# Moving every fourth residual add of the last stage from VectorE to GpSimd

## The chip, the cores and the metric

The kernel runs on the 8 NeuronCores of one Trainium2 chip. Each core takes one batch element, a 4096 x 1024 float32 array, and all weights; the cores don't talk to each other. The metric is the device time of the slowest core in microseconds (us), the median of several runs.

## The reference

The function is two residual blocks over `x` of shape (8, 4096, 1024). The first is a causal running mean between two layer norms, the second a "slot" block whose result is again normalised before it is added:

```python
x = x + _layernorm(_L0_attn_ref(_layernorm(x, axis=-1)), axis=-1)   # wei @ x: causal mean over tokens
x = x + _layernorm(_L0_ffn_ref(_layernorm(x, axis=-1), ...), axis=-1)
...
# end of _L0_ffn_ref: alpha (4096 x 64) routes tokens to 64 slots
slot_values = y @ wvp + bvp                       # 64 x 1024
out = jnp.einsum('bts,bsd->btd', alpha, slot_values)
return out @ wo + bo
```

The change touches only the very last step, for each token row: the product of `alpha` with a 64 x 1024 matrix, the layer norm of that row, and its addition to `x`.

## The kernel before

A core holds its whole `x` in SBUF as `sb_x`, 32 tiles of 128 rows x 1024 columns. The program is written out by hand, engine by engine, with semaphores between the engines; nothing is reordered by a scheduler, so each engine runs its instructions in the order in which the loops emit them. It has four stages: the causal mean (to about 320 us), routing with the gathering of slot inputs (to about 567 us), the small 64-row slot mathematics with its weight transfers (to about 728 us), and the last stage, from 728 us to the end, which the change is about.

In the last stage tiles go in pairs: pair p is tiles 2p and 2p+1, and there are 16 pairs (`NPAIR`). For each tile j:

- TensorE (PE) writes `p_f[j % 4]`, 128 x 1024 float32 in PSUM, from `sb_alphaT` and `sb_sv2` (L1109). Four PSUM buffers exist; tile j may start when the `fn` and the statistics of tile j-4 are through.
- VectorE (DVE) computes batch-norm statistics of `p_f`, two instructions a tile, four a pair (`VBN`, shown at L192), and then `combine` (L213 to L233): eight tiny instructions on 128 x 2 or 128 x 8 elements that turn them into mean and variance for the pair. Two of the eight matter below: the TENSOR_TENSOR `tmp<-bn6x` (128 x 8, second of the eight; called the first small product) and the TENSOR_TENSOR `tmp<-stat` (128 x 2, fifth; called the second small product). Both have both inputs in SBUF.
- ScalarE (ACT) turns the variance into a reciprocal square root with Ln and Exp (`rs5`), and DVE's `p5tail` (a TENSOR_SCALAR and a TENSOR_TENSOR) makes the bias. Since DVE runs `p5tail(pr - 1)` ahead of the statistics of pair pr, the loop pair by pair is serial: statistics, combine, ACT, tail, next statistics.
- ACT then writes the normalised tile to `fnb` (`fn`, an Identity activation of 128 x 1024), one of four buffers. It does so for pair p while DVE works on the statistics of pair p+1.
- The add into `sb_x` is done by GpSimd (POOL, L1171) for tiles with j % 4 != 1, and by DVE (`vadd`, L1122) for the eight tiles with j % 4 == 1. DVE emits the vadd of tile 4k+1 after the tail of pair 2k+1.
- SyncE (SP) sends four tiles at a time, 2 MB, to the output (L1179).

Below, the stretch of pair p is the time from the first statistics instruction of pair p to that of pair p+1. In the stretch of an odd pair (1, 3, 5, ...) ACT writes tiles 4k and 4k+1, so POOL has one add, and the vadd closes the stretch. In the stretch of an even pair (from 2 on) ACT writes tiles 4k+2 and 4k+3, and POOL has two adds. `sX5` counts POOL's adds, `sX5o` counts DVE's.

Of the kernel before, what the change touches and what calls it, by code (L numbers as in the profile page):

```python
# [10 lines left out]
OP = mybir.AluOpType  # L11
# [15 lines left out]
NT = 32  # L27
D = 1024
# [51 lines left out]
def _build(stage, prev=None):  # L80
    V = (prev or {}).get
# [35 lines left out]
    with es:  # L117
# [3 lines left out]
        sb_x = sbt("sb_x", [P, NT * D])  # L121
# [50 lines left out]
        def VTT(out, a, b_, op):  # L172
            return gv.emit([out], [a, b_], lambda: v_.tensor_tensor(out, a, b_, op=op))  # L173

        def VTS(out, a, s1, s2, op0, op1=None):
            ins = [a] + [x for x in (s1, s2) if x is not None and not isinstance(x, float)]
            if op1 is None:
                return gv.emit([out], ins, lambda: v_.tensor_scalar(out, a, s1, None, op0=op0))  # L178
            return gv.emit([out], ins, lambda: v_.tensor_scalar(out, a, s1, s2, op0=op0, op1=op1))
# [11 lines left out]
        def VBN(out, a):  # L191
            return gv.emit([out], [a], lambda: v_.bn_stats(out, a))  # L192
# [10 lines left out]
        def SACT(out, in_, func, bias=0.0, scale=1.0, accum=None):  # L203
            extra = [x for x in (bias, scale) if not isinstance(x, float)]
            outs = [out] + ([accum] if accum is not None else [])
            return gs.emit(outs, [in_] + extra,
                           lambda: s_.activation(out, in_, func, bias=bias, scale=scale,  # L207
                                                 accum_out=accum))

        def SC(k, j, n=1):  # L210
            return stat[:, k * NT + j:k * NT + j + n]

        def combine(km, kv, bn6, pj, n, extra_e2):  # L213
            view = bn6[:].rearrange("p (j g k) -> p j g k", k=3, g=4)[:, pj:pj + n]
            mus = view[:, :, :, 1]
            cvs = view[:, :, :, 2]
            t0 = tmp4[:, 0:4 * n].rearrange("p (j g) -> p j g", g=4)
            a2 = tmp4[:, 16:16 + n]
            b1_ = tmp4[:, 20:20 + n]
            b2_ = tmp4[:, 24:24 + n]  # L220
            b3_ = tmp4[:, 28:28 + n]
            c1_ = tmp4[:, 32:32 + n]
            VRED(SC(km, pj, n), mus, OP.add)
            VTT(t0, mus, mus, OP.mult)
            VRED(a2, cvs, OP.add)
            VRED(b1_, t0, OP.add)
            VTT(b2_, SC(km, pj, n), SC(km, pj, n), OP.mult)
            if extra_e2 is None:
                VTS(b3_, a2, 1.0 / 1024.0, EPS, OP.mult, OP.add)
            else:  # L230
                VSTT(b3_, a2, 1.0 / 1024.0, extra_e2, OP.mult, OP.add)
            VSTT(c1_, b1_, 0.25, b3_, OP.mult, OP.add)
            return VSTT(SC(kv, pj, n), b2_, -1.0 / 16.0, c1_, OP.mult, OP.add)  # L233
# [11 lines left out]
        @blk.sync  # L245
        def _(s):
            s.dma_start(out=c_tri[:], in_=ctri_d).then_inc(semC, 16)
            s.dma_start(out=c_eye[:], in_=ceye_d).then_inc(semC, 16)
            s.dma_start(out=c_e2[:], in_=ce2_d).then_inc(semC, 16)
            s.dma_start(out=c_one[:], in_=cone_d).then_inc(semC, 16)  # L250
            for ch in range(8):
                s.dma_start(out=sb_x[:].rearrange("p (j c) -> p j c", c=D)[:, 4 * ch:4 * ch + 4, :],
                            in_=x_r[:, 4 * ch:4 * ch + 4, :]).then_inc(semX[ch], 16)
# [434 lines left out]
        if stage >= 3:  # L688
# [36 lines left out]
            sX5 = sem("sX5")  # L725
            sX5o = sem("sX5o")
# [365 lines left out]
            fnb = sb4("fnb", [P, 4 * D])  # L1092
# [22 lines left out]
            def _gp_count(m):  # L1115
                return sum(1 for j2 in range(m + 1) if j2 % 4 != 1)

            @blk.vector
            def _(v):
                def vadd(jo):  # L1120
                    v.wait_ge(sSSG, V(("fn", jo), 0))
                    v.tensor_tensor(sb_x[:, jo * D:(jo + 1) * D], fnb[:, (jo % 4) * D:(jo % 4 + 1) * D],  # L1122
                                    sb_x[:, jo * D:(jo + 1) * D], op=OP.add).then_inc(sX5o, 1)

                def p5tail(q):
                    v.wait_ge(sSSG, V(("rs5", q), 0))
                    VTS(tmp4[:, 48:48 + 2], SC(SM_MX, 2 * q, 2), -0.25, None, OP.mult)
                    val["p5", q] = VTT(SC(SM_B1, 2 * q, 2), tmp4[:, 48:48 + 2], SC(SM_S1, 2 * q, 2), OP.mult)

                for pr in range(NPAIR):  # L1130
                    if pr >= 1:
                        p5tail(pr - 1)
                    if pr >= 2 and pr % 2 == 0:
                        vadd(4 * ((pr - 2) // 2) + 1)
                    v.wait_ge(sCS, NT + 2 * pr + 2)
                    for j in (2 * pr, 2 * pr + 1):
                        VBN(bn6x[:, j * 12:j * 12 + 6], p_f[j % 4][:, 0:DH])
                        val["bn5", pr] = VBN(bn6x[:, j * 12 + 6:j * 12 + 12], p_f[j % 4][:, DH:D])
                    val["c5", pr] = combine(SM_MX, SM_VX, bn6x, 2 * pr, 2, None)
                p5tail(NPAIR - 1)  # L1140
                vadd(NT - 3)

            @blk.scalar
            def _(sc):
                if _DBG3:
                    sc.wait_ge(sDBG, 128)
                for j in range(NT + 2):
                    if j % 2 == 0 and j >= 2 and (j - 2) // 2 < NPAIR:
                        pr = (j - 2) // 2
                        sc.wait_ge(sSVG, V(("c5", pr), 0))  # L1150
                        SACT(SC(SM_G1, 2 * pr, 2), SC(SM_VX, 2 * pr, 2), AF.Ln)
                        val["rs5", pr] = SACT(SC(SM_S1, 2 * pr, 2), SC(SM_G1, 2 * pr, 2), AF.Exp, scale=-0.5)
                    if j >= 2 and (j - 2) < NT:
                        jj = j - 2
                        sc.wait_ge(sSVG, V(("p5", jj // 2), 0))
                        if jj >= 4:
                            if jj % 4 == 1:
                                sc.wait_ge(sX5o, (jj - 1) // 4)
                            else:
                                sc.wait_ge(sX5, _gp_count(jj - 4))  # L1160
                        val["fn", jj] = SACT(fnb[:, (jj % 4) * D:(jj % 4 + 1) * D],
                                             p_f[jj % 4][:], AF.Identity,
                                             bias=SC(SM_B1, jj), scale=SC(SM_S1, jj))

            @blk.gpsimd
            def _(g):
                for j in range(NT):
                    if j % 4 == 1:
                        continue
                    g.wait_ge(sSSG, V(("fn", j), 0))  # L1170
                    g.tensor_tensor(sb_x[:, j * D:(j + 1) * D], fnb[:, (j % 4) * D:(j % 4 + 1) * D],  # L1171
                                    sb_x[:, j * D:(j + 1) * D], op=OP.add).then_inc(sX5, 1)

            @blk.sync
            def _(s):
                for gg in range(8):
                    s.wait_ge(sX5, 3 * gg + 3)
                    s.wait_ge(sX5o, gg + 1)
                    s.dma_start(out=out_r[:, 4 * gg:4 * gg + 4, :],  # L1179
                                in_=sb_x[:].rearrange("p (j c) -> p j c", c=D)[:, 4 * gg:4 * gg + 4, :]  # L1180
                                ).then_inc(sOUT, 16)
                s.wait_ge(sOUT, 8 * 16)
# [61 lines left out]
```

## Time and profile before

| what | before |
|---|---|
| median of 2 runs | 855.65 us (855.05 to 856.25) |
| profiled execution, its own time | 854.35 us |
| its span on the slowest core (core 0) | 852.8 us |
| spans of the 8 cores | 846.6 to 852.8 us |
| busy over the span: PE, DVE, ACT, POOL | 355.8, 328.3, 276.0, 144.9 us |
| POOL's adds of the last stage, 24 of them | 55.8 us, mean 2339 ns |
| POOL's idle time before them | 81.2 us |

The span runs from the first to the last instruction of a core; the time of the same execution is 1.55 us longer. Busy shares over the whole span say little here, because the four stages have different limits: the last one is read by itself, with the timeline, in which each row gives the start in us, the duration in us, the engine, the line, the operation and how many equal instructions were merged, and in brackets how long the engine stood idle and for whom.

### The profile page before, as it was taken

The numbers are of one execution on the slowest core, as the hardware profiler recorded it, in microseconds if no ns is written. First come the engines' busy times: TensorE is split into PE (matmuls) and PEld (weight loads), VectorE is DVE, ScalarE is ACT, GpSimd is POOL, SyncE is SP. The second block draws the span as 40 slices with busy tenths as digits, with TensorE's granted clock in tenths as the row PEclk, the third lists the DMA queues.
The fourth block names the chain that finished last, engine by engine and source line by source line (L and its number), as shares of the span: only waits on it lengthen the run. The fifth ranks groups of instructions, "written<-read, shape, count | busy, mean of one in ns | idle before, by whom it ended". The sixth has DMA issues, their size and how long they took to land.

```text
span 852.8 us, 7019 instructions; the slowest of 8 cores (846.6 to 852.8 us)
## 1 busy us (share of the span) xinstructions
PE 355.8 (42%) x1737; PEld 129.2 (15%) x1737; DVE 328.3 (38%) x1057; ACT 276.0 (32%) x344; POOL 144.9 (17%) x83
## 2 busy tenths in 40 slices
PE   0002363453445434878775227642222475422220
PEld 0001010000000002434433123222111111000000
DVE  0004535444452557456521004661020100588883
ACT  0001343434334244665753007750001000333332
POOL 2001242232323240000000002000000000255453
PEclk9999555555555555978986555555555555555555
DMA  7997899999990001000001551013522323042424
GB/s 205 255 280 210 99 124 99 120 101 120 103 117 7 0 1 38 1 1 2 1 1 37 111 111 2 2 37 84 118 68 65 99 71 101 0 187 109 197 99 197
DMA packets 69287, 76.29 MB, mean 89 GB/s; under 512 B 53216, under 2 KB 57312, under 8 KB 68640
## 3 DMA queue, kind: packets, MB, share of 16 engines
q0 software_dynamic: 4800, 22.25, 23.3%
q1 hardware_dynamic: 64448, 53.60, 20.9%
q8 instruction: 15, 0.25, 0.1%
q14 instruction: 24, 0.20, 0.1%
HBM read 68.72 MB, written 36.70 MB: 124 GB/s over the span
## 4 chain that ended last, share of the span: by engine, by line
PE 31%; DVE 28%; DMA 13%; issue 10%; ACT 8%; another core or an unknown queue 8%; DVEq 1%; POOLq 0%; ACTq 0%; POOL 0%; SPq 0%
DVE bn6x L192 11%; PE p_h L564 8%; DVE bn6c L192 5%; DMA whhT<-whh_bf 4%; DMA whhT<-wih_bf 4%; PE pcs L406 4%; DVE tmp L173 4%; PE pcs L414 3%; ACT x1b L207 2%; PE p_si L678 2%; PE ptot L418 2%; PE pcs L410 2%; PE p_xt L594 1%; PE p_gi L801 1%
## 5 line engine op out<-in xcount | busy, mean ns | idle before, releaser
L207 ACT ACTIVATE stat<-stat 128x2 f32<-128x2 f32 (+1 forms) x64 | 13.1, 204 | 277.7 <-DVE stat L184 275.9
L432 POOL TENSOR_TENSOR sb_x<-anb,sb_x 128x1024 f32<-128x1024 f32 x32 | 74.3, 2342 | 163.3 <-ACT anb L207 163.3
L406 PE MATMUL pcs<-x1b,s_tri 128*128 128x512 bf16 x64 | 32.8, 615 | 132.2 <-ACT x1b L207 132.2
L192 DVE BATCH_NORM_STATS2 bn6c<-pcs 128x6 f32<-128x512 f32 x64 | 39.9, 685 | 115.9 <-PE pcs L414 110.8
L192 DVE BATCH_NORM_STATS2 bn6x<-sb_x 128x6 f32<-128x512 f32 x128 | 77.5, 677 | 0.0
L564 PE MATMUL p_h<-x3t,sb_w1a 128*128 128x512 bf16 x256 | 72.2, 452 | 12.2 <-DVE bn6x L192 7.9
L1171 POOL TENSOR_TENSOR sb_x<-fnb,sb_x 128x1024 f32<-128x1024 f32 x24 | 55.8, 2339 | 81.2 <-ACT fnb L207 81.2
L1109 PE MATMUL p_f<-sb_sv,sb_alphaT 64*128 64x512 bf16 x64 | 31.8, 607 | 70.0 <-ACT fnb L207 62.5
L207 ACT ACTIVATE x2bf<-sb_x,stat 128x1024 bf16<-128x1024 f32 x32 | 36.4, 1137 | 52.0 <-PE p_at L684 51.7
L207 ACT ACTIVATE x3b<-sb_x,stat 128x1024 bf16<-128x1024 f32 x32 | 37.9, 1233 | 46.1 <-DVE stat L173 27.1
L192 DVE BATCH_NORM_STATS2 bn6x<-p_f 128x6 f32<-128x512 f32 x64 | 39.8, 684 | 18.9 <-PE p_f L1109 18.5
L195 DVE COPY x3t<-p_xt 128x1024 bf16<-128x1024 bf16 x32 | 22.1, 691 | 51.3 <-PE p_xt L594 50.5
L207 ACT ACTIVATE x1b<-sb_x,stat 128x1024 bf16<-128x1024 f32 x32 | 39.2, 1229 | 6.5 <-DVE tmp L178 5.8
L207 ACT ACTIVATE fnb<-p_f,stat 128x1024 f32<-128x1024 f32 x32 | 36.8, 1200 | 11.8 <-DVE stat L173 11.8
L678 PE MATMUL p_si<-x2bf,sb_alpha 128*64 128x512 bf16 x64 | 32.3, 607 | 19.5 <-DVE m8b L201 14.9
L207 ACT ACTIVATE anb<-pcs,stat 128x1024 f32<-128x1024 f32 x32 | 37.8, 1185 | 0.0
L564 PEld LDWEIGHTS p_h<-x3t,sb_w1a 128*128 128x128 bf16 x256 | 28.3, 113 | 53.6 <-issue 34.4
L731 POOL DMA_DIRECT2D sb_bz<-bih x1 | 0.5, 520 | 192.7 <-PE p_gh L668 192.7
L594 PE MATMUL p_xt<-s_eye,x3b 128*128 128x128 bf16 x256 | 20.0, 230 | 31.0 <-ACT x3b L207 30.7
L418 PE MATMUL ptot<-x1b,s_tri 128*1 128x512 bf16 x64 | 29.1, 552 | 0.0
L414 PE MATMUL pcs<-carry,s_tri 1*128 1x512 bf16 x60 | 28.9, 579 | 0.0
L178 DVE TENSOR_SCALAR sb_alpha<-aub,zcol 128x64 bf16<-128x64 f32 x32 | 8.6, 269 | 51.7 <-PE p_at L684 48.1
(171 smaller groups left out, 509.1 us busy)
## 6 DMA issues: line engine op xcount, KB each, us to landing
sb_x<-x SPq DMA_DIRECT2D x8, 2048.0 KB, 36.9
out<-sb_x SPq DMA_DIRECT2D x8, 2048.0 KB, 6.6
whh_bf<-Whh POOLq DMA_DIRECT2D x1, 6144.0 KB, 58.6
wih_bf<-Wih POOLq DMA_DIRECT2D x1, 6144.0 KB, 115.2
wv_bf<-wv POOLq DMA_DIRECT2D x1, 2048.0 KB, 142.2
wvp_bf<-wvp POOLq DMA_DIRECT2D x1, 2048.0 KB, 161.0
wo_bf<-wo POOLq DMA_DIRECT2D x1, 2048.0 KB, 179.3
wst<-wv_bf SPq DMA_DIRECT2D x8, 256.0 KB, 2.7
```

The costliest lines, as they stand in the source:

```text
L173: return gv.emit([out], [a, b_], lambda: v_.tensor_tensor(out, a, b_, op=op))
L192: return gv.emit([out], [a], lambda: v_.bn_stats(out, a))
L207: lambda: s_.activation(out, in_, func, bias=bias, scale=scale, accum_out=accum))
L406: ins = t.matmul(b[:, h * DH:(h + 1) * DH], c_tri[:], x1t[:, h * DH:(h + 1) * DH], start=True, stop=(j == 0))
L414: ins = t.matmul(b[:, h * DH:(h + 1) * DH], c_tri[0:1, :], carry[:, h * DH:(h + 1) * DH], start=False, stop=True)
L418: ins = t.matmul(ptot[0:1, h * DH:(h + 1) * DH], c_tri[:, 127:128], x1t[:, h * DH:(h + 1) * DH], start=(j % 2 == 0), stop=(j % 2 == 1 and ...
L432: g.tensor_tensor(sb_x[:, j * D:(j + 1) * D], anb[:, (j % 3) * D:(j % 3 + 1) * D], sb_x[:, j * D:(j + 1) * D], op=OP.add).then_inc(sX2, 1)
L564: ins = t.matmul(p_h4[jc][:, 0:DH], w1av[:, dc, jc * P:(jc + 1) * P], x3t4[:, dc * DH:(dc + 1) * DH], start=(dc == 0), stop=(dc == 7))
L594: ins = t.transpose(p_xt[j % 2][:, dc * P:(dc + 1) * P], x3v[:, dc * P:(dc + 1) * P], c_eye[:])
L678: t.matmul(p_si[0:NS, h * DH:(h + 1) * DH], alv, x2v[:, h * DH:(h + 1) * DH], start=(j == 0), stop=(j == NT - 1))
L1109: ins = t.matmul(pf[:, h * DH:(h + 1) * DH], sb_alphaT[:, j * P:(j + 1) * P], sb_sv2[:, h * DH:(h + 1) * DH], start=True, stop=True)
L1171: g.tensor_tensor(sb_x[:, j * D:(j + 1) * D], fnb[:, (j % 4) * D:(j % 4 + 1) * D], sb_x[:, j * D:(j + 1) * D], op=OP.add).then_inc(sX5, 1)
```

## The change

DVE no longer does any of the last stage's adds. POOL does all 32, in tile order, each waiting for its `fn`. The semaphore `sX5o` is not used any more: ACT waits, before it overwrites an `fnb` buffer, until the add of tile j-4 is counted in `sX5`, and SP waits for `sX5` to reach 4, 8, and so on.

```diff
@@ vector @@
-                def vadd(jo):
-                    v.wait_ge(sSSG, V(("fn", jo), 0))
-                    v.tensor_tensor(sb_x[:, jo * D:(jo + 1) * D], fnb[:, (jo % 4) * D:(jo % 4 + 1) * D],
-                                    sb_x[:, jo * D:(jo + 1) * D], op=OP.add).then_inc(sX5o, 1)
-
...
                     if pr >= 1:
                         p5tail(pr - 1)
-                    if pr >= 2 and pr % 2 == 0:
-                        vadd(4 * ((pr - 2) // 2) + 1)
                     v.wait_ge(sCS, NT + 2 * pr + 2)
...
                 p5tail(NPAIR - 1)
-                vadd(NT - 3)
@@ scalar @@
                         if jj >= 4:
-                            if jj % 4 == 1:
-                                sc.wait_ge(sX5o, (jj - 1) // 4)
-                            else:
-                                sc.wait_ge(sX5, _gp_count(jj - 4))
+                            sc.wait_ge(sX5, jj - 3)
@@ gpsimd @@
                 for j in range(NT):
-                    if j % 4 == 1:
-                        continue
                     g.wait_ge(sSSG, V(("fn", j), 0))
                     g.tensor_tensor(...).then_inc(sX5, 1)
@@ sync @@
-                    s.wait_ge(sX5, 3 * gg + 3)
-                    s.wait_ge(sX5o, gg + 1)
+                    s.wait_ge(sX5, 4 * gg + 4)
```

On DVE, the place where the tail of pair 1 passes to the statistics of pair 2 reads as follows before the change (`tmp` and `stat` are the small statistics tiles, the last two rows ahead of L1122 are the tail):

```order
L184 SCALAR_TENSOR_TENSOR tmp<-tmp 128x2
L184 SCALAR_TENSOR_TENSOR stat<-tmp 128x2
L178 TENSOR_SCALAR tmp<-stat 128x2
L173 TENSOR_TENSOR stat<-tmp,stat 128x2
L1122 TENSOR_TENSOR sb_x<-fnb,sb_x 128x1024
L192 BN_STATS bn6x<-p_f 128x6 x4
L188 TENSOR_REDUCE stat<-bn6x 128x2
L173 TENSOR_TENSOR tmp<-bn6x 128x8
```

and as follows with the change:

```order
L184 SCALAR_TENSOR_TENSOR tmp<-tmp 128x2
L184 SCALAR_TENSOR_TENSOR stat<-tmp 128x2
L178 TENSOR_SCALAR tmp<-stat 128x2
L173 TENSOR_TENSOR stat<-tmp,stat 128x2
L192 BN_STATS bn6x<-p_f 128x6 x4
L188 TENSOR_REDUCE stat<-bn6x 128x2
L173 TENSOR_TENSOR tmp<-bn6x 128x8
```

One DVE instruction of 128 x 1024 elements is gone between tail and statistics, at eight such places; all pairs now read alike.

On POOL, the end of the program reads, as a piece of the difference:

```order
 L739 DMA sb_brow<-bvp 1x16x64
 L741 DMA sb_brow<-bo 1x16x64
-L1165 UNCONDITIONAL_BRANCH
-L1171 TENSOR_TENSOR sb_x<-fnb,sb_x 128x1024 x24
+L1154 UNCONDITIONAL_BRANCH
+L1158 TENSOR_TENSOR sb_x<-fnb,sb_x 128x1024 x32
 L117 UNCONDITIONAL_BRANCH
```

POOL's run of adds grows from 24 to 32, and the stretches of odd pairs have two adds like those of even pairs. PE's and SP's instructions are the same but for the waits.

## Rows read from the trace of the kernel before

**Rows 1.** Windows view: two stretches of the last stage, busy us of each engine.
```profile
core 0: us, PE busy (x) PEld busy (x) DVE busy (x) ACT busy (x) POOL busy (x), PEclk, DMA share, GB/s
763.60:777.54 13.94, 4.03 (x8) 0.53 (x8) 11.65 (x30) 5.42 (x8) 6.98 (x3) 0.50 0.38 152
...
833.32:853.00 19.68, 0.00 (x0) 0.00 (x0) 6.08 (x16) 5.01 (x6) 6.97 (x3) 0.50 0.50 199
```

**Rows 2.** Waits view, last stage: engine and line, waited for, total us, times, longest.
```profile
POOL sb_x L1171 <- ACT fnb L207: 81.2, 16, 28.5
PE p_f L1109 <- ACT fnb L207: 62.5, 13, 5.8
```

**Rows 3.** Groups of DVE instructions in the last stage: busy us, mean ns.
```profile
L192 DVE BATCH_NORM_STATS2 bn6x<-p_f 128x6 f32<-128x512 f32 x64 | 39.8, 684 | 18.9 <-PE p_f L1109 18.5 <-issue 0.3
L173 DVE TENSOR_TENSOR tmp<-stat 128x2 f32<-128x2 f32 x16 | 16.0, 1003 | 0.0
L173 DVE TENSOR_TENSOR tmp<-bn6x 128x8 f32<-128x8 f32 x16 | 11.3, 704 | 0.0
L1122 DVE TENSOR_TENSOR sb_x<-fnb,sb_x 128x1024 f32<-128x1024 f32 x8 | 9.8, 1226 | 0.0
...
L188 DVE TENSOR_REDUCE tmp<-tmp 128x2 f32<-128x8 f32 x16 | 2.6, 160 | 0.5
```

**Rows 4.** Timeline, the stretch of an odd pair (pair 5).
```profile
763.60 2.49 DVE L192 BATCH_NORM_STATS2 bn6x<-p_f 128x6 f32<-128x512 f32 x4
763.86 2.30 ACT L207 ACTIVATE fnb<-p_f,stat 128x1024 f32<-128x1024 f32 x2 [0.74 <-DVE stat L173]
765.21 2.34 POOL L1171 TENSOR_TENSOR sb_x<-fnb,sb_x 128x1024 f32<-128x1024 f32 x1 [3.31 <-ACT fnb L207]
...
766.27 1.30 DVE L173 TENSOR_TENSOR tmp<-bn6x 128x8 f32<-128x8 f32 x1
...
767.75 0.15 DVE L173 TENSOR_TENSOR tmp<-stat 128x2 f32<-128x2 f32 x1
...
769.60 1.23 DVE L1122 TENSOR_TENSOR sb_x<-fnb,sb_x 128x1024 f32<-128x1024 f32 x1
```

**Rows 5.** Timeline, the stretch of the even pair behind it (pair 6).
```profile
770.74 2.48 DVE L192 BATCH_NORM_STATS2 bn6x<-p_f 128x6 f32<-128x512 f32 x4
771.20 4.64 POOL L1171 TENSOR_TENSOR sb_x<-fnb,sb_x 128x1024 f32<-128x1024 f32 x2 [3.66 <-ACT fnb L207]
...
773.41 0.16 DVE L173 TENSOR_TENSOR tmp<-bn6x 128x8 f32<-128x8 f32 x1
...
773.75 2.11 DVE L173 TENSOR_TENSOR tmp<-stat 128x2 f32<-128x2 f32 x1
...
777.54 2.49 DVE L192 BATCH_NORM_STATS2 bn6x<-p_f 128x6 f32<-128x512 f32 x4
```

**Rows 6.** Timeline of pair 2: POOL's two adds apart, and DVE's product between them.
```profile
743.04 2.34 POOL L1171 TENSOR_TENSOR sb_x<-fnb,sb_x 128x1024 f32<-128x1024 f32 x1 [3.60 <-ACT fnb L207]
...
745.35 2.34 POOL L1171 TENSOR_TENSOR sb_x<-fnb,sb_x 128x1024 f32<-128x1024 f32 x1
...
745.30 0.16 DVE L173 TENSOR_TENSOR tmp<-bn6x 128x8 f32<-128x8 f32 x1
```

**Rows 7.** Timeline, the first stretch with an add (pair 1) and its end.
```profile
737.11 2.34 POOL L1171 TENSOR_TENSOR sb_x<-fnb,sb_x 128x1024 f32<-128x1024 f32 x1 [28.54 <-ACT fnb L207]
...
738.59 0.88 DVE L173 TENSOR_TENSOR tmp<-bn6x 128x8 f32<-128x8 f32 x1
...
742.63 2.48 DVE L192 BATCH_NORM_STATS2 bn6x<-p_f 128x6 f32<-128x512 f32 x4
```

**Rows 8.** Timeline, one pause of ACT, and the end of the last stretch.
```profile
754.97 0.20 ACT L207 ACTIVATE stat<-stat 128x2 f32<-128x2 f32 x1 [0.37 <-ACT stat L207]
...
839.31 1.23 DVE L1122 TENSOR_TENSOR sb_x<-fnb,sb_x 128x1024 f32<-128x1024 f32 x1
...
840.92 4.64 POOL L1171 TENSOR_TENSOR sb_x<-fnb,sb_x 128x1024 f32<-128x1024 f32 x2 [3.65 <-ACT fnb L207]
```

## The prediction

> **What bounds the kernel now.** The change touches nothing before 728 us, so I read the last stage alone. The windows come first [rows 1]: while four tiles pass (13.94 us), DVE is busy 11.65 us, POOL 6.98, ACT 5.42, PE 4.03. DVE sets the pace. The waits agree [rows 2]: POOL stood idle 81.2 us for ACT's `fnb`, and PE waited 62.5 us for PSUM buffers; both are ahead of the loop. The loop is the serial one of statistics, combine, ACT, tail.
>
> The DVE groups then show something odd [rows 3]. A small reduce of 128 x 8 elements takes 160 ns, but the two small products take 1003 ns (128 x 2) and 704 ns (128 x 8) on the mean. They can't be long by their size, so part of "busy" DVE is waiting. The timeline says for whom. In the odd stretch the first small product starts at 766.27 and lasts 1.30 us, to 767.57 [rows 4]; POOL's add ended at 765.21 + 2.34 = 767.55. The second product of the same stretch, with POOL idle, takes 0.15. In the even stretch the second product starts at 773.75 and ends at 775.86; POOL's two adds ended at 775.84 [rows 5]. So a small DVE product with both inputs in SBUF that starts during a POOL add ends 0.02 us behind that add. The statistics instructions, which read PSUM, don't mind: four take 2.49 us in the odd stretch and 2.48 in the even one. Of the 27.3 us in the two groups, 32 x 0.16 = 5.1 would be their work; some 22 us is waiting on POOL.
>
> This is what the Trainium skill states (SBUF — State Buffer, Who interferes with whom): a DVE instruction with two SBUF inputs contends with a GpSimd instruction that reads SBUF, and the one that starts later is blocked until the first has finished. By that rule the change takes work off DVE and adds blocking to it, which is where it speaks against the change; the trace agrees, with the 1.30 us and 2.11 us above.
>
> **The change, part by part.**
>
> *Removed from DVE: eight adds.* One takes 1.23 us; it delays the next statistics by 770.74 - 769.60 = 1.14 us [rows 4, 5]. Seven of the eight lie between statistics and are on the path. The eighth starts at 839.31, behind the last tail, beside ACT and POOL, and costs nothing [rows 8].
>
> *Added to POOL: eight adds of 2.34 us.* POOL has the idle time for them [rows 2], so by itself this costs nothing. Its price is what the adds block.
>
> *A stretch with the change.* All stretches now have two POOL adds, and no vadd. Count from the first statistics instruction (T = 0). ACT starts `fnb` at 763.86 - 763.60 = 0.26; POOL starts 765.21 - 763.86 = 1.35 later, at 1.61 [rows 4]. Two adds take 4.64, to 6.25 [rows 5]. Of DVE: the first small product comes up at 766.27 - 763.60 = 2.67 and waits for the first add, to 3.97, as it did. The second comes up at 767.75 - 763.60 = 4.15 [rows 4]. Before, POOL was idle by then; now its second add is running, from about 1.61 + (745.35 - 743.04) = 3.92 [rows 6]. So the product ends 0.02 behind it, at 6.27. From there to the next statistics is 777.54 - 775.86 = 1.68 [rows 5]. The stretch is 0.26 + 1.35 + 4.64 + 0.02 + 1.68 = 7.95 us.
>
> Why did an even stretch take only 6.80 before (770.74 to 777.54)? The vadd stood between tail and statistics while ACT and POOL were already on their way: POOL started 771.20 - 770.74 = 0.46 behind the statistics rather than 1.61. The vadd's 1.14 us was spent beside POOL's adds, and took them out of the way. Without it DVE comes up 1.15 us earlier and waits that much longer. So an even stretch gains nothing from the vadd ahead of it: together, odd and even go from 13.94 to 2 x 7.95 = 15.90.
>
> *The one unknown: who gets through at the boundary of two adds.* Before, the first product never waited with a second add queued. The nearest row is pair 2: POOL's first add ends at 743.04 + 2.34 = 745.38, the second starts at 745.35, and the product starts at 745.30 and takes 0.16, unhindered [rows 6]. The second add had long been ready, so POOL doesn't hold whatever it holds across two adds. A product that waits ends 0.02 behind an add, so with its 0.16 of work it was let in 0.14 before the add's end, and the second add starts only 0.03 before that end. I take it that the waiting product slips in and costs the second add nothing. Bounds: if it delays the second add by its whole 0.16, that is 15 x 0.16 = 2.4 us more; if it is not let in and waits for both adds, it ends at 6.27, and from the first product's end to the end of the tail is 769.60 - 767.57 = 2.03, so the stretch is 8.30, and 15 x 0.35 = 5.3 us more. Nothing at the boundary can save time, since the end of the second add is not sooner than 4.64 behind the start of the first.
>
> The skill's rule that the one issued first goes first (same page and section) gives the same order: the product waits since 2.67, the second add asks later. No run here shows a waiting product and a queued add at one boundary.
>
> *The waits.* ACT's new wait, for the add of tile j-4, is over two stretches old when it is asked: POOL is through a pair at 6.25 of 7.95. Nothing queues behind it. SP waits for the last of four adds, by either semaphore, and the final four still end with the add of tile 31. PE has over 5 us of slack a stretch: its 4.03 us of work for four tiles doesn't become late when the stretch grows. I cost these at zero.
>
> **The sum.** Pair 0 is unchanged, since POOL has nothing yet. In pair 1 the first product waits as before (0.88 us) [rows 7]; the second now waits for the second add, which ends at 737.11 + 4.64 = 741.75, and the statistics of pair 2 start at 741.75 + 0.02 + 1.68 = 743.45 instead of 742.63: +0.82. Then 14 stretches, pairs 2 to 15. Before they took 839.31 - 742.63 = 96.68 [rows 7, 8]. Now 14 x 7.95 = 111.30, and the one pause of ACT between Ln and Exp, idle for 0.37 [rows 8] and lengthening one stretch by about 0.3, I keep: 111.6, so +14.9. Behind the last tail ACT, two POOL adds and the last transfer follow as before [rows 1, 8]. In total +15.7 us.
>
> Against the profiled execution: span 852.8 + 15.7 = 868.5, time 854.35 + 15.7 = 870.05. The median of the runs lies 1.3 above that execution's time, so 855.65 + 15.7 = 871.35. I say **871.3 us**, 1.8% slower. About 2%, or 17.1 us here, is what a measurement of this kernel can tell from no change, so this falls just inside.
>
> **The rivals.**
>
> *A, the one above, 0.77.* 871.3, with 869.5 to 872.8 for its small terms and the scatter of runs (the two runs before lie 1.2 apart).
>
> *B, the product doesn't slip in, 0.10.* DVE waits through both adds: 855.65 + 15.7 + 5.3 = 876.7, slower by 2.5%. For it speaks that POOL, with its next add queued, may ask before the first is through; against it, that in pair 2 the product passed 0.05 before the second add. It decides from where both ask at once.
>
> *C, it slips in and delays the second add, 0.08.* Up to 2.4 us more, 873.7, slower by 2.1%. The decision falls at an additional 0.1 us a stretch, which carries A past the 2%. Against it: the adds of [rows 6] follow at 2.31 us with a product between them.
>
> *D, the saving is real, 0.04.* If the product waits were set by something other than POOL, DVE would lose 8 vadds and gain nothing: at best 8 x 1.14 = 9.1 us less, 846.5, which is 1.1% faster and still within 2%. Against it speaks the 0.02 us between the ends of POOL's adds and of the products in both stretches. For it speaks only the busy count, in which DVE is the fullest engine.
>
> **How the numbers follow.** Of A's 0.77 I put 0.66 below the 2% line and 0.11 above it. Within 2%: 0.66 + 0.04 (D) + 0.01 of C = 0.71. Slower by over 2%: 0.11 + 0.10 (B) + 0.07 of C = 0.28. The last 0.01 is a gain of over 2%, for which I see no mechanism. The range must leave out no more than 0.2: from 869 to 877 it holds A, B and C and leaves out D.
>
> **What the profile after would show.** Each stretch alike, 7.95 us from statistics to statistics, with the first small product near 1.30 us and the second near 2.1 us in all of them (means 1.20 and 2.0 over 16); POOL busy 4.64 in each; ACT's `fnb` starting 0.26 behind the statistics; last stage longer by 15.7 us on every core, the stages before unchanged. B would show a first product of 3.6 us and a second of 0.15. C would show POOL's adds more than 2.4 us apart. D would show stretches under 6 us. I would be wrong if POOL's adds themselves became longer when DVE asks beside them, or if something before 728 us moved.

## The result, and the profile after

| | before | changed |
|---|---|---|
| median | 856.44 us (8 runs, 853.33 to 858.97) | 873.12 us (9 runs, 872.02 to 875.15) |
| profiled execution | 854.35 us, span 852.8 | 870.80 us, span 869.2 |
| ratio | | 1.0194, 95% interval 1.0177 to 1.0212 |

The change makes the kernel 1.9% slower, 15.2 to 18.2 us by the interval. The trace says where it went. First the two groups of small products on DVE, in the view of groups of the last stage (line, engine, operation, busy us, mean ns), which answer to [rows 3]:

```profile
L173 DVE TENSOR_TENSOR tmp<-stat 128x2 f32<-128x2 f32 x16 | 31.8, 1985 | 0.0
L173 DVE TENSOR_TENSOR tmp<-bn6x 128x8 f32<-128x8 f32 x16 | 19.2, 1200 | 0.0
...
L188 DVE TENSOR_REDUCE tmp<-tmp 128x2 f32<-128x8 f32 x16 | 2.6, 160 | 0.5
```

DVE gave up eight adds worth 9.8 us of its busy time, and the two products, whose work is unchanged, grew from 27.3 to 51.0 us. The reduce next to them still takes 160 ns. So DVE's busy count went up while its work went down: the count includes waiting.

The windows of four tiles show the same for one repetition, to be set beside 13.94 us with DVE busy 11.65 and POOL 6.98 in [rows 1]:

```profile
760.00:775.90 15.90, 4.04 (x8) 0.54 (x8) 13.61 (x29) 5.42 (x8) 9.27 (x4) 0.50 0.35 132
```

PE and ACT are busy as long as before (4.04 and 5.42 us, against 4.03 and 5.42), in 15.90 us instead of 13.94. The timeline of one of its two stretches, core 2, answers to [rows 4] and [rows 5]:

```profile
767.95 2.49 DVE L192 BATCH_NORM_STATS2 bn6x<-p_f 128x6 f32<-128x512 f32 x4
768.21 2.30 ACT L207 ACTIVATE fnb<-p_f,stat 128x1024 f32<-128x1024 f32 x2 [0.75 <-DVE stat L173]
769.56 4.64 POOL L1158 TENSOR_TENSOR sb_x<-fnb,sb_x 128x1024 f32<-128x1024 f32 x2 [3.32 <-ACT fnb L207]
...
770.63 1.30 DVE L173 TENSOR_TENSOR tmp<-bn6x 128x8 f32<-128x8 f32 x1
...
772.11 2.11 DVE L173 TENSOR_TENSOR tmp<-stat 128x2 f32<-128x2 f32 x1
...
775.90 2.49 DVE L192 BATCH_NORM_STATS2 bn6x<-p_f 128x6 f32<-128x512 f32 x4
```

Read it from the top. ACT starts 0.26 us behind the statistics and POOL 1.35 later. The first product comes up at 2.68 and ends at 771.93, when POOL's first add is through. The second comes up at 4.16 and ends at 774.22; POOL's second add ended at 769.56 + 4.64 = 774.20. Then 1.68 us to the next statistics. From pair 1 on both products wait in every stretch now, where before each waited in every second one. The stretch is 775.90 - 767.95 = 7.95 us.

POOL's last row closes the account, beside [rows 8]:

```profile
856.98 4.64 POOL L1158 TENSOR_TENSOR sb_x<-fnb,sb_x 128x1024 f32<-128x1024 f32 x2 [3.31 <-ACT fnb L207]
```

On core 2 of the changed kernel POOL's last pair of adds starts 856.98 - 737.55 = 119.43 us behind its first one; on core 0 of the kernel before it was 840.92 - 737.11 = 103.81. The difference, 15.62 us, lies wholly in the last stage, and it is the same on all eight cores: 119.40 to 119.46 us against 103.81 to 103.85. The spans of the two cores differ by 16.4 us: another 0.44 us lies ahead of POOL's first add and 0.34 behind the start of its last pair. Where POOL's first add starts differs by much more than that between the cores of one execution (730.60 to 737.11 us before, 727.15 to 737.55 after), so nothing shows this remainder to come from the change.

### The profile page after: what moved, and what is told of

Its sections match the earlier page's. It is cut to its first block, busy times and chain, and to the rows that moved or that the text cites. A ratio compares the mean times of both kernels' runs of the same rounds, so it can differ in the third digit from the quotient of the medians.

```text
span 869.2 us, 6998 instructions; the slowest of 8 cores (858.2 to 869.2 us)
## 1 busy us (share of the span) xinstructions
PE 351.2 (40%) x1724; PEld 129.3 (15%) x1737; DVE 342.8 (39%) x1049; ACT 275.9 (32%) x344; POOL 163.3 (19%) x91
## 4 chain that ended last, share of the span: by engine, by line
DVE 30%; PE 30%; DMA 13%; ACT 9%; issue 8%; another core or an unknown queue 8%; DVEq 1%; POOLq 0%; ACTq 0%; POOL 0%; SPq 0%
DVE bn6x L192 11%; PE p_h L564 8%; DVE tmp L173 6%; DVE bn6c L192 5%; DMA whhT<-wih_bf 4%; DMA whhT<-whh_bf 4%; PE pcs L406 4%; PE pcs L414 3%; ACT x1b L207 2%; PE p_si L678 2%; PE ptot L418 2%; PE pcs L410 1%; ACT x2bf L207 1%; PE p_gi L801 1%
## 5 line engine op out<-in xcount | busy, mean ns | idle before, releaser
L1158 POOL TENSOR_TENSOR sb_x<-fnb,sb_x 128x1024 f32<-128x1024 f32 x32 | 74.2, 2339 | 78.6 <-ACT fnb L207 78.6
L564 PE MATMUL p_h<-x3t,sb_w1a 128*128 128x512 bf16 x248 | 69.7, 450 | 14.8 <-DVE bn6x L192 7.6
L173 DVE TENSOR_TENSOR tmp<-stat 128x2 f32<-128x2 f32 (+1 forms) x48 | 36.6, 763 | 0.3 <-issue 0.3
```

Source lines behind the costliest of these rows:

```text
L564: ins = t.matmul(p_h4[jc][:, 0:DH], w1av[:, dc, jc * P:(jc + 1) * P], x3t4[:, dc * DH:(dc + 1) * DH], start=(dc == 0), stop=(dc == 7))
```

## The experiments

My theory is that a small DVE product with both inputs in SBUF waits for the POOL add that runs beside it, that this wait sets the length of a stretch, and that the DVE add in front of the statistics cost little because it was spent while ACT and POOL were already on their way to the adds that the products wait for. The main rival is that DVE is simply full, and that work taken off it or put on it moves the time by its own length. All ratios are to the kernel before, run on the same chip.

**1. One DVE add in every stretch (`e1_dve_odd`).** DVE adds the odd tiles, POOL the even ones (the waits of ACT and SP follow; they are left out here):

```diff
-                    if pr >= 2 and pr % 2 == 0:
-                        vadd(4 * ((pr - 2) // 2) + 1)
+                    if pr >= 2:
+                        vadd(2 * (pr - 2) + 1)
...
                 vadd(NT - 3)
+                vadd(NT - 1)
...
@@ gpsimd @@
-                    if j % 4 == 1:
+                    if j % 2 == 1:
                         continue
```

> DVE adds all odd tiles (one per stretch, always between the tail and the next statistics), POOL all even ones. My theory (a small DVE product with two SBUF inputs waits for the POOL add that runs, and a DVE add ahead of the statistics is spent beside POOL): every stretch has one POOL add from 0.46 to 2.80 us behind the first statistics, the first small product comes up at 2.67 and waits 0.15 us, the second doesn't wait; stretch 4.85 + 1.14 + 0.14 = 6.13 us, 14 of them 85.8 us instead of 96.7, and one POOL add fewer at the end: some 12 us faster than before, ratio 0.986. Rival (DVE is the bound by its work alone): eight more adds of 1.14 us on DVE make it 9 us slower than before, ratio 1.011.

Measured: 848.55 us, ratio 0.9834 (0.9784 to 0.9885). Eight more adds on DVE made the kernel faster. The timeline of one stretch, and the last two adds:

```profile
768.03 1.23 DVE L1122 TENSOR_TENSOR sb_x<-fnb,sb_x 128x1024 f32<-128x1024 f32 x1
...
769.17 2.48 DVE L192 BATCH_NORM_STATS2 bn6x<-p_f 128x6 f32<-128x512 f32 x4
...
769.64 2.34 POOL L1172 TENSOR_TENSOR sb_x<-fnb,sb_x 128x1024 f32<-128x1024 f32 x1 [3.65 <-ACT fnb L207]
...
771.84 0.17 DVE L173 TENSOR_TENSOR tmp<-bn6x 128x8 f32<-128x8 f32 x1
...
772.18 0.15 DVE L173 TENSOR_TENSOR tmp<-stat 128x2 f32<-128x2 f32 x1
...
836.04 2.34 POOL L1172 TENSOR_TENSOR sb_x<-fnb,sb_x 128x1024 f32<-128x1024 f32 x1 [3.66 <-ACT fnb L207]
837.10 2.37 DVE L1122 TENSOR_TENSOR sb_x<-fnb,sb_x 128x1024 f32<-128x1024 f32 x1 [1.44 <-ACT fnb L207]
```

The stretches are 6.00 us (769.17 to 775.17), a little under the 6.13 I expected. The first product starts at 771.84, 0.14 us ahead of the recorded end of the add (771.98), and takes 0.17: it doesn't wait. I had counted to the recorded end, but a product is let in some 0.14 us before it. The rival's 1.011 is out.

The last two rows show that the wait isn't one of small instructions. DVE's last add comes up while POOL's runs and takes 2.37 us instead of 1.23. It ends at 839.47, 1.23 us behind 838.24, and that is again 0.14 us ahead of the recorded end of POOL's add (838.38). The DVE adds ahead of the statistics didn't wait because POOL was idle when they ran: 768.03 to 769.26, with POOL's add from 769.64 on.

**2. Idle work on DVE in place of its add (`e2_after_fill`).** In the changed kernel, two statistics instructions on a constant tile stand where the vadd used to be, in every stretch:

```diff
                     if pr >= 1:
                         p5tail(pr - 1)
+                    if pr >= 2:
+                        VBN(tmp4[:, 52:58], sb_alpha[:, 0:DH])
+                        VBN(tmp4[:, 58:64], sb_alpha[:, DH:D])
```

> The changed kernel with two more statistics instructions on a constant tile (some 1.2 us of DVE work with one input, results unused) where the DVE adds used to stand, in each of 14 stretches. My theory: they run beside ACT and the start of POOL's adds, DVE comes up 1.2 us later and waits 1.2 us less for POOL, stretches stay at 7.95 us and the time equals that of the changed kernel, 1.018 to 1.021 times before. Rival (DVE's work is the pace): 14 x 1.2 = 17 us more, ratio 1.04.

Measured: 876.58 us, ratio 1.0172 (1.0125 to 1.0219), the changed kernel's own ratio within the intervals. The filler's row and the two groups of products:

```profile
L173 DVE TENSOR_TENSOR tmp<-stat 128x2 f32<-128x2 f32 x16 | 31.4, 1962 | 0.0
L192 DVE BATCH_NORM_STATS2 tmp<-sb_alpha 128x6 f32<-128x512 bf16 x28 | 17.9, 682 | 0.0
L173 DVE TENSOR_TENSOR tmp<-bn6x 128x8 f32<-128x8 f32 x16 | 3.3, 205 | 0.0
```

17.9 us of DVE work were added and cost next to nothing: from POOL's first pair to its last the slowest core took 119.68 us, against 119.43 in the changed kernel, and 0.2 of the difference lies in a single stretch. The first product's group shrank from 19.2 to 3.3 us. The end of POOL's second add sets the stretch, and DVE may do 1.2 us more before it. This is the place that the vadd had.

**3. The double dose (`e5_fill_double`).** The same with four idle instructions.

```diff
                     if pr >= 2:
-                        VBN(tmp4[:, 52:58], sb_alpha[:, 0:DH])
-                        VBN(tmp4[:, 58:64], sb_alpha[:, DH:D])
+                        for kf in range(2):
+                            VBN(tmp4[:, 52:58], sb_alpha[:, 0:DH])
+                            VBN(tmp4[:, 58:64], sb_alpha[:, DH:D])
```

> The changed kernel with four idle statistics instructions (2.4 us of one-input DVE work) between tail and statistics in each of 14 stretches, twice the dose of the filler run. My theory: the first small product comes up about 5.1 us behind the tail, inside POOL's second add, and waits for its end at 6.27; the second then doesn't wait, and 2.03 us later the next stretch starts: 8.30 us a stretch instead of 7.95, so 2.4 us of work cost 0.35. Rival (DVE's work is the pace beyond some fixed wait): 7.95 + 1.2 = 9.15 us.

Measured: one time of 882.28 us, 1.027 times the before of that chip. The timeline shows the stretches:

```profile
794.34 4.64 POOL L1162 TENSOR_TENSOR sb_x<-fnb,sb_x 128x1024 f32<-128x1024 f32 x2 [3.65 <-ACT fnb L207]
795.09 2.47 DVE L192 BATCH_NORM_STATS2 bn6x<-p_f 128x6 f32<-128x512 f32 x4
...
797.75 1.25 DVE L173 TENSOR_TENSOR tmp<-bn6x 128x8 f32<-128x8 f32 x1
...
799.18 0.15 DVE L173 TENSOR_TENSOR tmp<-stat 128x2 f32<-128x2 f32 x1
```

POOL's adds end at 798.98, the first product at 799.00, and the next statistics of this kind start at 803.38: 8.29 us a stretch against 8.30 expected and 9.15 by the rival. The other cores and stretches agree (8.29 or 8.30, and about 0.2 or 0.3 more in three of 14), so one run is enough for this reading. Now it is the first product that waits for the second add, and the second product doesn't wait.

**4. Without POOL's second add (`e3_pool_half`).** POOL adds only the even tiles, nobody the odd ones, whose sum is therefore missing from the output (the waits of ACT and SP follow; they are left out here):

```diff
-                for j in range(NT):
+                for j in range(0, NT, 2):
                     g.wait_ge(sSSG, V(("fn", j), 0))
```

> The changed kernel without the adds of the 16 odd tiles (their normalised values are computed but not added, so the output lacks them); POOL has one add a stretch. My theory: the second product no longer waits, stretch 4.85 + 1.15 = 6.00 us instead of 7.95; last stage some 15.8 us shorter than before the change, time about 840. Rival (POOL's adds don't hold DVE): stretches stay near 7.95, or fall to 4.85 if no product waits at all.

Measured: one time of 842.21 us, 0.978 of the before of that chip. The statistics start at 763.54, 769.54 and 775.54, the first product takes 1.30 us and the second 0.15: stretches of 6.00 us. The second add's price is 7.95 - 6.00 = 1.95 us, the whole wait of the second product, though POOL, with both adds, is idle for 3.31 of the 7.95 us.

**5. No products with two SBUF inputs (`e4_one_input`).** All adds stay on POOL; `combine` and the tail are written with one tensor input each. `VBA` is a new helper for `bn_aggr`, which turns the batch-norm statistics of a tile into mean and variance:

```diff
-                    val["c5", pr] = combine(SM_MX, SM_VX, bn6x, 2 * pr, 2, None)
+                    for i in range(2):
+                        VBA(tmp4[:, 2 * i:2 * i + 2], bn6x[:, (2 * pr + i) * 12:(2 * pr + i + 1) * 12])
+                    val["c5", pr] = VTS(SC(SM_VX, 2 * pr, 2), tmp4[:, 1:4:2], EPS, None, OP.add)
@@ p5tail @@
-                    VTS(tmp4[:, 48:48 + 2], SC(SM_MX, 2 * q, 2), -0.25, None, OP.mult)
-                    val["p5", q] = VTT(SC(SM_B1, 2 * q, 2), tmp4[:, 48:48 + 2], SC(SM_S1, 2 * q, 2), OP.mult)
+                    for i in range(2):
+                        val["p5", q] = VTS(SC(SM_B1, 2 * q + i), tmp4[:, 2 * i:2 * i + 1],
+                                           SC(SM_S1, 2 * q + i), -1.0, OP.mult, OP.mult)
```

> The changed kernel, all 32 adds on POOL, with the eight small instructions of combine replaced in the last stage by two aggregations of the statistics and one TENSOR_SCALAR, and the tail by two TENSOR_SCALARs with a per-row scalar: no DVE instruction of the last stage has two tensor inputs in SBUF any more. My theory: nothing on DVE waits for POOL, the DVE loop needs about 4.1 us a stretch and POOL's 4.64 us become the bound; the last POOL add ends near 737 + 16 x 4.64 = 811 us, some 34 us before that of the kernel before, so about 822 us, ratio 0.96. If the per-row scalar or a TENSOR_SCALAR on float32 is held up by POOL too, small TENSOR_SCALARs of 1 us and more appear and stretches are 6 to 8 us (ratio 0.99 to 1.02). Rival (only the number of DVE instructions counts): 6 fewer of about 0.16 us in each stretch save 16 x 1 = 16 us from the changed kernel, ratio 1.00, with no change in who waits for POOL.

Measured: 833.14 us, ratio 0.967 (0.9594 to 0.9746). The expectation of POOL-bound stretches of 4.64 us and about 822 us was not met. POOL's pairs of adds follow each other at 4.95 us (752.29 to 757.24), and the timeline shows a wait that I had only named as possible:

```profile
752.29 4.63 POOL L1164 TENSOR_TENSOR sb_x<-fnb,sb_x 128x1024 f32<-128x1024 f32 x2 [0.26 <-ACT fnb L210]
...
753.10 0.40 DVE L195 BATCH_NORM_AGGREGATE tmp<-bn6x 128x2 f32<-128x12 f32 x2
753.60 1.05 DVE L178 TENSOR_SCALAR stat<-tmp 128x2 f32<-128x2 f32 x1
...
755.35 0.33 DVE L179 TENSOR_SCALAR stat<-tmp,stat 128x1 f32<-128x1 f32 x2 [0.70 <-ACT stat L210]
```

The TENSOR_SCALAR of 128 x 2, with one input, ends at 754.65, 0.02 us behind the first add (752.29 + 2.34 = 754.63). It takes 0.17 us in pair 0, where POOL is idle, and 0.70 to 1.11 in the other 15. It is on the serial path, so the first add's end sets the stretch: 0.02 to the end of the TENSOR_SCALAR, then ACT, the tail and `fnb` to the start of the next pair of adds, 757.24. The two aggregations ahead of it and the TENSOR_SCALARs of 128 x 1 behind it run during the same two adds and don't wait. So "two SBUF inputs" is not the whole condition. The Trainium skill (VectorE: DVE Perf Modes, Mode 2×_2P, and SBUF — State Buffer, Who interferes with whom) gives one that would fit the 128 x 2: a TENSOR_SCALAR from SBUF to SBUF can take both read ports, and with them contend with GpSimd, when the outermost dimension above one is even, or equal in source and destination. What it says of an instruction with a single column, like the 128 x 1, is less plain, so it doesn't foretell the difference. I did not separate that from other differences of the two TENSOR_SCALARs (number of columns, stride, the per-row scalar), and which of them decides stays open.

**6. Without that TENSOR_SCALAR either (`e6_one_bias`).** Epsilon moves into ACT's Ln as its bias; one instruction ahead of the loop fills `tmp4[:, 63:64]` with it, and the aggregations alone are now what ACT waits for. The two lines that matter, against the kernel of experiment 5:

```diff
-                    val["c5", pr] = VTS(SC(SM_VX, 2 * pr, 2), tmp4[:, 1:4:2], EPS, None, OP.add)
...
-                        SACT(SC(SM_G1, 2 * pr, 2), SC(SM_VX, 2 * pr, 2), AF.Ln)
+                        SACT(SC(SM_G1, 2 * pr, 2), tmp4[:, 1:4:2], AF.Ln, bias=tmp4[:, 63:64])
```

> The one-input kernel with all adds on POOL, without the TENSOR_SCALAR that adds epsilon (it waited 1.10 us for POOL in each stretch); epsilon goes in as the bias of ACT's Ln. My theory: no DVE instruction waits for POOL any more, the DVE loop needs about 3.9 us, POOL's 4.64 us a pair is the bound; stretch 4.64 to 4.70 instead of 4.95, some 4 us faster than the one-input kernel, ratio 0.960 to 0.965. If an aggregation or the tail's TENSOR_SCALAR takes over the wait, the stretch stays at 4.95.

Measured: 821.40 us, ratio 0.9571 (0.9539 to 0.9602), a little faster than the 0.960 to 0.965 expected. POOL's row for the whole stage, and the wait that now stands ahead of ACT:

```profile
738.28 73.58 POOL L1164 TENSOR_TENSOR sb_x<-fnb,sb_x 128x1024 f32<-128x1024 f32 x32 [27.43 <-ACT fnb L210]
```

```profile
ACT fnb L210 <- POOL sb_x L1164: 12.7, 15, 1.3
```

POOL runs its 32 adds with no recorded gap in 73.58 us, 2.30 each, and ACT waits for POOL to free `fnb` buffers, 12.7 us in total. Only here is POOL the bound, and its stretch of two adds is 4.60 us rather than the 4.64 I had taken: adds that follow without a gap come 2.30 apart. From the first add to the end of the last this stage is 5.5 us shorter than in experiment 5 (73.58 against 79.13); the rest of the difference of the two medians lies ahead of the stage or between the chips. The product waits are gone; the same 32 adds on POOL that took from 737.55 to 861.62 in the changed kernel, 124.07 us, take 73.58.

**7. The same statistics, the old split of adds (`e7_one_bias_before`).** The edits of 5 and 6 in the kernel before, so that only the split differs from 6.

> The same one-input statistics in the kernel before the change (DVE still adds tiles 4k+1). My theory: with nothing on DVE held up but the adds themselves, DVE is the bound at 3.9 us a stretch plus 1.14 us in every second one, 8.9 to 9.3 us per four tiles, against 9.3 of the kernel that gives POOL all adds: the two are equal within 0.5%, and the 17 us that the change costs are gone. Rival (POOL is the slower adder and giving it work costs by itself): the kernel with all adds on POOL stays some 15 us slower than this one.

Measured: 821.96 us, ratio 0.9569 (0.9545 to 0.9593), against 0.9571 in experiment 6: with no product held up, the change that costs 1.9% in the original kernel makes no difference that the times can show. POOL's last row shows a small one:

```profile
809.00 4.64 POOL L1177 TENSOR_TENSOR sb_x<-fnb,sb_x 128x1024 f32<-128x1024 f32 x2 [1.56 <-ACT fnb L210]
```

POOL's first add starts at 741.85 here, so from there to the end of its last it is 813.64 - 741.85 = 71.79 us, 1.8 less than the 73.58 of experiment 6, and all eight cores agree. DVE sets the pace with 8.94 us for four tiles, where POOL took 9.20. So the rival that giving adds to the slower adder costs by itself some 15 us is out; what it does cost, where POOL becomes the bound, is 1.8 us, 0.2% of the time.

Both kernels are 4.3% faster than the kernel before, the fastest of this study. Not all of that is waiting that has gone. A stretch in which no product waits still took 6.00 - 1.14 = 4.86 us without its DVE add in experiment 1, and takes 3.91 here, with fewer small instructions on the serial path. Of the 13.94 - 8.94 = 5.0 us saved per four tiles that is 1.9; the waits are the other 3.1 (1.15 for the first product, 1.96 for the second).

## Why the prediction was right

I said 871.3 us, 15.7 us more; measured were 873.12, and 16.7 more (15.2 to 18.2). By its steps:

- *The eight DVE adds give nothing back.* Right. The filler run puts 17.9 us of work in their place at almost no cost, and the run with one DVE add in every stretch is faster than before. But the prediction has the vadd "spent beside POOL's adds", and so has the expectation of experiment 1. In the rows it ran from 769.60 to 770.83, beside ACT's `fnb`, and POOL's adds began at 771.20 [rows 4, 5]. The price is the same; beside a POOL add it would have waited too, as the last one of experiment 1 did.
- *POOL has room, and its adds cost by what they block.* Right. Leaving out the second add shortens the stretch by 1.95 us, although POOL was idle for 3.31 of the 7.95; taking the blocked instructions away (6 and 7) brings the cost of the change from 15.6 us in this stage down to 1.8.
- *The stretch of 7.95 us.* Measured 7.95, and both products as forecast: means of 1.20 and 1.985 us against 1.20 and 2.0.
- *The boundary of two adds.* The product slips in between: in the changed kernel it ends 0.03 us behind the first add although the second is queued, and POOL's two adds still take 4.64. Rival B had the product shut out there and C the second add delayed; the trace shows neither, on any core. The run with one DVE add in every stretch narrows it: a product is let in about 0.14 us ahead of the recorded end of an add.
- *The sum.* From POOL's first pair to its last, 15.62 us were added, against 15.7. The median that the forecast was set on, 855.65 of two runs, became 856.44 with eight; 856.44 + 15.7 = 872.1 would have been 1.0 below the measured time. That last 1.0 us doesn't lie in the loop that the sum describes, which grew by 15.6 us on every core; it is inside the scatter of what comes before and behind it, and inside the interval.
- *The 2% line.* I gave 0.71 to "within 2%", and the ratio is 1.0194 with an interval that reaches over 1.02. The stated side is right by little, as the text had it, and partly by luck: set against the 855.65 us of two runs that the forecast started from, 873.12 is 1.0204. The runs can't tell on which side of 2% the change lies.
- *The waits of ACT, SP and PE at zero.* Right: in the last stage ACT waits for DVE's variance and `p5tail`, never for POOL, and the final adds follow the last tail as before. One reading in that paragraph is loose: the add that ACT's new wait asks for isn't over two stretches old. ACT's `fnb` of 776.16 (core 2) asks for the first add of POOL's pair of 761.61, which ended at 763.95, a stretch and a half before. It makes no difference to the sum.

What the argument missed shows in experiment 5 and doesn't touch the forecast: I took two SBUF inputs for the condition of waiting, which is enough for the products of this kernel, but a one-input instruction waited too.

## What to carry to other kernels

Before work is moved to an engine with idle time, ask which small instructions of the other engine will then run beside it and can't: here a 0.15 us instruction took up to 2.1 us, and it was on the serial path. A group of tiny instructions whose mean is ten times that of its neighbours is waiting, not working, and its ends, set beside the ends of the other engine's instructions, name the cause. A split of the adds that keeps POOL's adds away from the products gained 1.7% (experiment 1). More came from a shorter form of the small instructions that doesn't wait: with it both splits end 4.3% below the kernel before, where without it they differ by 1.9%.

## What the runs showed of the hardware

- A DVE TENSOR_SCALAR of 128 x 2 float32 from SBUF to SBUF with an immediate waited for a POOL add (0.70 to 1.11 us beside one, 0.17 with POOL idle), while TENSOR_SCALARs of 128 x 1 with a per-row scalar (two in 0.33 us), batch-norm aggregations from 128 x 12 (0.20 us each), statistics of a constant SBUF tile (0.68 us) and reduces (0.16 us) did not.
- A DVE add of 128 x 1024 float32 waits as well: 2.37 us beside a POOL add, 1.23 with POOL idle.
- A waiting DVE instruction is let in about 0.14 us ahead of the recorded end of the POOL add, even with the next add queued, and that next add isn't late: two take 4.64 us with a product between them (the changed kernel) or without one (experiment 3, the double dose).
- POOL's add of 128 x 1024 float32 is recorded with 2.34 us, but back to back 32 of them take 73.58 us, 2.30 each.
